# Spreading the attention values over head pairs on ScalarE instead of POOL, in a fused vision-transformer block

### What does this kernel compute?

```python
h = einsum('bnf,of->bno', patches(x), W) + b + pos_emb          # 1024 tokens x 256
xh = heads(layernorm(h))                                        # 16 heads of 16
q_c = rms_norm(xh @ W_DQ.T @ W_UQ.T) * q_norm_w;  q = concat(q_c, q_c @ W_QR.T)
k_c, v = split(xh @ W_DKV.T @ W_UKV.T)
k = concat(rms_norm(k_c) * k_norm_w, xh @ W_KR.T)
attn = softmax(q @ k.T * scale + causal)
h = h + (attn @ v) @ W_O.T
y_e = relu(layernorm(h) @ W1[e] + b1[e]) @ W2[e] + b2[e]        # 4 experts
out = h + sum_i where(k >= i, u / i, 0) * y_[(token + i - 1) % 4]   # u: sigmoid routing
```

### What was edited?

The four masked copies of a group are made by ScalarE (Copy with a scale for each partition) and not by POOL (multiplication by a scalar for each partition). They move from stage 2 of the group to its stage 4. ScalarE waits once for the ones that POOL writes beside the values, by a new semaphore.

```diff
-        setup_pe, setup_u, setup_done = sem("setup_pe"), sem("setup_u"), sem("setup_done")
+        setup_pe, setup_u, setup_done, ones_ready = sem("setup_pe"), sem("setup_u"), sem("setup_done"), sem("ones_ready")
...
                     for i in range(2):
                         r = act.activation(qs[:, g % 2, :, :, i, :], q, ACT.Copy, scale=kp("par")[:, i:i + 1])
                     r.then_inc(qs_ready, 1)
+                elif s == 4:
+                    act.wait_ge(vt_ready, g + 1)
+                    if g == 0:
+                        act.wait_ge(ones_ready, 1)
+                    for n in range(4):
+                        r = act.activation(vs[:, gg, :, :, :, n, 0:HD].rearrange("p c j h d -> p (c j h) d"),
+                                           tbuf[:, gg, :, :].rearrange("p c (x d) -> p (c x) d", d=HD), ACT.Copy,
+                                           scale=kp("quad")[:, n:n + 1])
+                    r.then_inc(v_ready, 1)
                 elif s == 5:
...
                 elif s == 6:
                     pool.wait_ge(stats2_ready, g + 1)
                     rsqrt(GROUPS + g, std2_ready)
-                elif s == 2:
-                    pool.wait_ge(vt_ready, g + 1)
-                    for n in range(4):
-                        r = pool.tensor_scalar(vs[:, gg, :, :, :, n, 0:HD].rearrange("p c j h d -> p (c j h) d"),
-                                               tbuf[:, gg, :, :].rearrange("p c (x d) -> p (c x) d", d=HD),
-                                               kp("quad")[:, n:n + 1], None, ALU.mult)
-                    r.then_inc(v_ready, 1)
-
...
-            link(pool.tensor_copy(vs[:, :, :, :, :, :, HD].rearrange("p g c j i h -> p (g c j i) h"),
-                                  kp("quad").unsqueeze(1).to_broadcast([P, 4 * NC_ * GI, 4])))
+            pool.tensor_copy(vs[:, :, :, :, :, :, HD].rearrange("p g c j i h -> p (g c j i) h"),
+                             kp("quad").unsqueeze(1).to_broadcast([P, 4 * NC_ * GI, 4])).then_inc(ones_ready, 1)
```

### What did one profiled run look like?

How to read it: one execution, slowest core, us unless ns; L and a number is a source line. 1 busy time by engine, 2 the same in 40 slices (tenths; PEclk the granted TensorE clock), 3 DMA queues, 4 the chain that set the end, 5 groups by cost and what they waited for, 6 DMA issues and landing times.

```text
span 292.4 us, 5117 instructions
## 1 busy us (share of the span) xinstructions
PE 256.5 (88%) x2016; PEld 223.9 (77%) x2016; DVE 180.6 (62%) x421; ACT 143.9 (49%) x283; POOL 98.1 (34%) x94
## 2 busy tenths in 40 slices
PE   3858673599768999997989999999999999999996
PEld 2647442378657899886866898898899899899896
DVE  0252674957697796589997669583483593442551
ACT  1112554621552784737678715924955932912920
POOL 5342899932020550037395010070086070000000
PEclk9897959569999999999999999999999999999999
DMA  7924415006200000003221000031036002000001
GB/s 238 375 92 129 157 38 180 0 4 222 103 2 0 1 2 2 0 2 99 84 62 49 0 2 0 2 111 35 0 104 186 0 0 74 0 0 2 0 20 54
DMA packets 11655, 17.79 MB, mean 61 GB/s; under 512 B 1008, under 2 KB 7280, under 8 KB 11632
## 3 DMA queue, kind: packets, MB, share of 16 engines
q1 hardware_dynamic: 11632, 17.47, 18.5%
HBM read 16.42 MB, written 1.05 MB: 60 GB/s over the span
## 4 chain that ended last, share of the span: by engine, by line
PE 64%; DVE 18%; ACT 5%; POOL 5%; DMA 4%; issue 2%; SPq 1%; ACTq 0%
PE psum L348 63%; DMA hid<-setup 3%; POOL vs L616 3%; DVE hid_l L796 2%; DVE nk L686 2%; ACT hid L571 1%; DVE bnst L679 1%; ACT hid_h L570 1%; POOL rstd L624 1%; DMA raw<-w 1%; DVE ssq L723 1%; POOL w2l L630 1%; DVE nk L710 1%; DVE acc L749 1%; DVE nk L747 1%
## 5 line engine op out<-in xcount | busy, mean ns | idle before, releaser
L348 PE MATMUL psum<-w2h,hid_h 128*128 128x256 f32 x256 | 73.6, 288 | 0.0
L570 ACT ACTIVATE hid_h<-psum,keep_sb 128x512 fp32r<-128x512 f32 (+1 forms) x80 | 48.6, 607 | 50.9 <-PE psum L348 43.3
L348 PE MATMUL psum<-w2l,hid_h 128*128 128x256 f32 x256 | 72.4, 283 | 0.0
L348 PE MATMUL psum<-w2h,hid_l 128*128 128x256 f32 x256 | 72.4, 283 | 0.0
L796 DVE TENSOR_TENSOR hid_l<-hid,hid_h 128x512 fp32r<-128x512 f32 (+1 forms) x80 | 49.0, 625 | 37.1 <-ACT hid L571 37.0
L348 PE MATMUL psum<-x2t_h,w1h 128*128 128x512 f32 (+1 forms) x160 | 58.0, 362 | 4.7 <-ACT hid L571 2.9
L348 PE MATMUL psum<-x2t_l,w1h 128*128 128x512 f32 (+1 forms) x160 | 55.5, 347 | 0.0
L348 PE MATMUL psum<-x2t_h,w1l 128*128 128x512 f32 (+1 forms) x160 | 55.4, 346 | 0.0
L348 PEld LDWEIGHTS psum<-w2h,hid_h 128*128 128x128 f32 x256 | 49.0, 191 | 0.7
L348 PEld LDWEIGHTS psum<-w2l,hid_h 128*128 128x128 f32 x256 | 49.1, 192 | 0.2
L348 PEld LDWEIGHTS psum<-w2h,hid_l 128*128 128x128 f32 x256 | 49.0, 191 | 0.0
(11 more groups left out here) (81 smaller groups left out, 280.4 us busy)
## 6 DMA issues: line engine op xcount, KB each, us to landing
raw<-w SPq DMA_DIRECT2D x40, 256.0 KB, 2.9
xt<-x_t SPq DMA_DIRECT2D x8, 384.0 KB, 3.1
out<-acc SPq DMA_DIRECT2D x8, 128.0 KB, 1.7
wtok_sb<-wtok_t SPq DMA_DIRECT2D x2, 384.0 KB, 4.7
acc<-setup SPq DMA_DIRECT2D x1, 512.0 KB, 6.7
b_sb<-b_rows SPq DMA_DIRECT2D x1, 512.0 KB, 5.5
keep_sb<-keep SPq DMA_DIRECT2D x1, 482.5 KB, 6.5
hid<-setup SPq DMA_DIRECT2D x1, 320.0 KB, 7.4
```

Source lines behind the costliest of these rows:

```text
L348: return pe.matmul(o, a, b, start=first, stop=last, skip_group_check=not group)
L570: act.activation(hid_h[:, fc, 0:width], ps, ACT.Relu, bias=b1)
```

### How long did it take before?

| what | value |
|---|---|
| median of 3 runs (lowest, highest) | 293.95 us (292.68, 294.87) |
| the profiled execution: its own time; span | 294.33 us; 292.4 us |
| PE busy (share of the span) | 256.5 us (88%) |
| DVE busy | 180.6 us (62%) |
| ACT busy | 143.9 us (49%) |
| POOL busy | 98.1 us (34%) |
| spreading on POOL, `vs<-tbuf`, x32 | 30.4 us, 969 ns each |
| low halves on POOL, `w1l`, `w2l`, x40 | 52.8 us |
| mean granted clock of PE | 0.953 |

### What happened to the run time?

Change in run time: +1.2%.

The changed kernel takes 297.9 us (median of 20 runs, 295.26 to 301.33), the kernel before 294.36 us beside it (20 runs): a ratio of 1.0123, 95% interval 1.0089 to 1.0157, so about 3.6 us slower. The profiled execution has a span of 295.0 us at a mean clock of 0.948.

What follows compares the result with a forecast made beforehand. The prediction took a serial chain of waits over POOL, not TensorE's work, to bound the kernel where the change acts. Terms -4 +1 -1 -0.5 = -4.5 us gave 289.5 us, range 286.5 to 293.

Steps and rivals of the forecast that it cites:

- POOL's 7.4 us come off the chain, so the Square of group 2 starts 4 us earlier.: Between 33 and 49 us, weight quarters land 5 to 7 us earlier without POOL's spreading; Square of group 2 gains 4 us.
- the 5.5 us of the sum: The gains forecast: 4 us from the earlier Square, 1 us from TensorE's clock, 0.5 us from VectorE beside a quieter POOL.
- In the first half the batches replace waiting for loads.: On ScalarE in the first half, batches of about 1.6 us fill time spent waiting for loads; no cost was charged.
- VectorE runs beside a quieter POOL, -0.5 us.: VectorE beside a POOL with less work perhaps gains 0.5 us.
- The batches of groups 4 to 7 cost 1 us in all.: On ScalarE, groups 4 to 7 were charged 1 us in all, since TensorE has other queued work there.
- two exponentials at 111 and 115 us: At 111.17 us a 1.27 us wait covers most of a batch; at 115.07 us ScalarE has no idle time, so a batch costs.
- TensorE's clock may stay up, -1 us.: Less idle TensorE early may keep its clock up, worth perhaps 1 us.
- The forecast's own other side: Early gain only 2 us; four late batches of 1.6 us on busy ScalarE cost 6.4: 298 us; slower overall had 0.12.

### Why was the prediction wrong?

The forecast was 289.5 us, 4.5 us faster; the kernel became 1.23% (0.89 to 1.57%) slower. The main cause of the slowdown is ScalarE at groups 6 and 7, where it was taken to have room and has none: two batches of 1.6 us stand in a queue that was busy 9.48 of 12 us and becomes busy 11.97, and TensorE waits 1.8 us, not 0.47, for the hidden-layer evictions behind them (ScalarE's moves of the hidden layer out of PSUM). With these two groups alone on ScalarE the kernel was 2.3 us slower. The gain that should have outweighed this did not come, which is the larger part of the miss: with groups 0 to 3 alone on ScalarE the kernel took 1.0009 of the time before. That the batches there take back what the freed POOL gives is shown by times; how they do it is traced only in part.

1. *POOL's 7.4 us come off the chain, so the Square of group 2 starts 4 us earlier.* The mechanism is right, the size was not. In the trace that Square (ScalarE's squaring of the projections) comes 1.6 us earlier, counted from the Square of group 0, and 1.0 to 1.8 us in three other traces without POOL's spreading in the first half: it then waits for its projection, whose end had not been read. VectorE had delayed that by 1.3 us, since POOL's low halves now run beside its multiplications. With the first half's spreading left out on both engines the kernel was 0.85% (0.46 to 1.25%) faster, so by the times POOL's freedom is worth 2.5 us and not the 5.5 us of the sum, where clock and a quieter POOL were counted in. The trace of that run does not show where these 2.5 us lie.

2. *"In the first half the batches replace waiting for loads."* This step failed. The loads come earlier too, so the wait that the batches were to fill (6.4 us between 30 and 56 us before) is gone. With groups 0 to 3 on ScalarE the kernel took 1.0009 (0.9974 to 1.0044) of the time before, against 0.9915 (0.9875 to 0.9954) without any spreading of them: about 2.8 us taken back (by an estimate from the two intervals, 1.2 to 4.3 us). The traces place 1.3 us: the first two batches (46.61 and 48.94 us, 1.71 us each) delay the splits behind them, so POOL's last two low halves fall on VectorE's two softmax subtractions, which take 0.97 and 1.20 us instead of 0.43. The Trainium skill's page "SBUF — State Buffer", section "Who interferes with whom", says that a VectorE instruction with two SBUF inputs contends with a GpSimd instruction that reads SBUF, and one with at most one such input (outside its 2-port modes) does not; by it the low halves hold up these subtractions and not the additions from PSUM. The trace agrees: 0.97 to 1.21 us against 0.42 us. The other 1.5 us of the 2.8 I could not place, and their cause stays open: clock and TensorE's wait for the last load of image patches differ from profile to profile by as much. From the Square of group 0 to that of group 4 the traces with batches there have 64.4, 64.5 and 66.8 us, the one without any 64.4, and those with POOL's spreading 64.0 to 64.6.

3. *VectorE runs beside a quieter POOL, -0.5 us.* The sign was wrong. POOL works less, but what is left, subtractions with two SBUF inputs, hinders VectorE more than the spreading did: the two multiplications before 40 us took 1.05 and 1.21 us instead of 0.42 and 0.56. The low halves had hindered it before too (subtractions of 1.08 and 0.83 us at 52.41 and 60.15 us); the change moved them to other instructions.

4. *The batches of groups 4 to 7 cost 1 us in all.* Groups 4 and 5 cost nothing (51.66 us before and 51.63 us after between the Squares of groups 4 and 7), since ScalarE had room there: it was busy 7.18 of 12 us (103 to 115 us) before. Groups 6 and 7 were mis-sized: with them alone on ScalarE the kernel was 0.78% (0.36 to 1.21%) slower, 2.3 us; with them left out on both engines 0.22% (-0.17 to 0.61%); with their batches moved behind the exponentials 1.20% (0.70 to 1.69%), where the trace has 1.6 us from a fall of the clock behind a wait of 2.05 us. So it is the load on ScalarE, and not only the place ahead of the exponentials. What the forecast had looked at, two exponentials at 111 and 115 us, belonged to groups 4 and 5; the stretch of groups 6 and 7, with evictions of 0.7 us in place of 0.48 and an engine busy 9.48 of 12 us, had not been read.

5. *TensorE's clock may stay up, -1 us.* No run shows this term; the mean granted clock was 0.953 before and 0.948 after. In the trace after, it fell to the 1.2 GHz level behind a wait of 2.15 us at 146 us and cost 1.5 us on 12 matmuls. In the three runs that differ from the kernel before only at groups 6 and 7 the wait there was 1.5 us and the clock stayed at 1.00. Whether the changed kernel falls there as a rule is not shown. A fall near 89 us, by which the changed kernel's trace differs from that before, stands also in those three, whose first half is that of before: it is not the change's.

The forecast's own other side, late batches on a busy ScalarE that feeds TensorE, at 298 us, names the cause of the slowdown, though it was at two groups and not four, and with all of the early gain lost. That its 298 us agrees with the measured 297.9 us is luck: its gain of 2 us and its cost of 6.4 us were both too large.

0.09% with the first half on ScalarE and 0.78% with groups 6 and 7 alone give 0.87%. The measured 1.23% is 0.36% more, which is within the intervals of these runs; the clock near 149 us may be the rest, which is not shown.

### What carries over to other kernels?

Idle time that an engine spends on a wait is not room for more work when the same change ends that wait; look for the room in the timeline that the change will leave. Work moved to an engine that feeds TensorE must be priced in every stage it enters: here the same batch cost nothing at groups 4 and 5 and about 1 us each at groups 6 and 7. The busy share of the stretch (7.18 of 12 us in the one, 9.48 in the other) tells the two apart, and the 49% of the span does not. Freeing an engine also moves its other work in time; read what that work will run beside.

### What did the runs show of the hardware?

A VectorE instruction with two SBUF operands was held until POOL's two-operand subtraction had ended (0.42 us became 0.97 to 1.21), while beside POOL's spreading, which has one tensor operand, the same form was only 0.1 us longer (0.54 us at 56.28 us before). The Trainium skill's page "SBUF — State Buffer", section "Who interferes with whom", makes no difference between POOL's forms that read SBUF. Here trace and page differ for the one-operand form, and the measurement decides.

An instruction of VectorE with one SBUF tensor operand, the normalisation of 128x256 elements with two scalars for each partition, took 1.31 us at 32.07 us after the change, beside two low halves of POOL (30.73 to 33.22 us), against 0.40 us alone at 29.95 us. No run here shows why.
